# A graph attention layer whose segment scans move inside the sums of the chunk before

### What does this kernel compute?

```python
edge_index = jnp.stack([src, dst])
x = _layernorm(x + _L0_gnn_ref(...))          # relations
x = _layernorm(x + _L1_gnn_ref(...))          # first attention layer
x = _layernorm(x + _L2_gnn_ref(...))          # two attention layers
x = _layernorm(x + _L3_gnn_ref(...))          # last attention layer

def _L1_gnn_ref(x, W, a_src, a_dst, edge_W, edge_b, bias, edge_attr, edge_index):
    h = (x @ W.T).reshape(n, H, D)
    src, dst = (edge_index[0], edge_index[1])
    h_src = h[src]
    h_dst = h[dst]
    alpha = jnp.einsum('ehd,hd->eh', h_src, a_src) + jnp.einsum('ehd,hd->eh', h_dst, a_dst)
    enc = jax.nn.relu(edge_attr @ edge_W.T + edge_b).reshape(-1, H, D)
    alpha = alpha + jnp.sum(enc * h_dst, axis=-1)
    alpha = jnp.where(alpha >= 0, alpha, 0.2 * alpha)
    amax = jax.ops.segment_max(alpha, dst, num_segments=n)
    ex = jnp.exp(alpha - amax[dst])
    denom = jax.ops.segment_sum(ex, dst, num_segments=n)
    attn = ex / jnp.maximum(denom[dst], 1e-10)
    out = jax.ops.segment_sum(h_src * attn[..., None], dst, num_segments=n)
    return out.reshape(n, H * D) + bias
```

### What was edited?

The first attention layer gets a function of its own, `attribute_edges`; the other three keep `attention_edges`, where only what served the attributes is taken out. In the new function:

- The logits are made two chunks ahead instead of one, so those of chunks 0 and 1 come before the first sum, and the last two chunks carry none.
- The head of chunk k+1 is cut into five steps on VectorE and four on TensorE. They stand inside chunk k's sums, one step a turn, from turn 4 on (`SCANS_AT`). The Exp of its weights stands in turn 8 of ScalarE.
- Three sum banks rotate instead of four. The bank that this frees holds the scans; the destination rows have two banks with one tile in each, and VectorE multiplies tile by tile.
- The first column of the one-hots, which the head made by a comparison and a matmul, is loaded once for all chunks.

```diff
+    SUMS = STEP - 1
+        sum_ps = [bank(f"sum_ps{i}") for i in range(SUMS)]
+        row_ps = [bank("row_ps0"), bank("row_ps1")]
+        weight_ps = bank("weight_ps")
+        scan_ps = bank("scan_ps")
+        enc_ps = bank("enc_ps")
...
+            def destination_row(turn, j, window):
+                n = turn * STEP + j
+                if n >= 2:
+                    pe.wait_ge(products_made, n - 1)
+                if j == SUMS:
+                    tile_terms(turn, j, window).then_inc(terms_done, 1)
+                pe.matmul(row_ps[n % 2][:, 0:FEAT], hot_f[:, turn % 2, j * P:(j + 1) * P],
+                          nt[:, bass.ds(window, 1), 0:FEAT].rearrange("p a f -> p (a f)"),
+                          start=True, stop=True).then_inc(dst_done, 1)
...
+            scans = [turn_logits_over, hand_ends_over, hand_entries_back, turn_tops_back]
+            def chunk(k, i, half):
+                logits_too = k + 2 < CHUNKS
+                pe.wait_ge(weights_made, k * 2 + 2)
+                for t in range(TURNS):
+                    turn = k * TURNS + t
+                    ahead = turn + 2 * TURNS
+                    if logits_too:
+                        turn_loaded(ahead)
+                        of = turn_windows(ahead)
+                    pe.wait_ge(hot_in[t % RING], 16 * (turn // RING + 1))
+                    for j in range(STEP):
+                        n = turn * STEP + j
+                        pe.wait_ge(weighted, n + 1)
+                        pe.wait_ge(sum_taken, n + 1)
+                        if not is_last(k) and t == 0 and j < SUMS:
+                            pe.wait_ge(terms_taken, (k + 1) * STEP + n % SUMS + 1)
+                        if logits_too and j < SUMS:
+                            tile_terms(ahead, n % SUMS, of[n % SUMS])
+                        pe.matmul(sum_ps[n % SUMS][:, 0:width], onehot[:, t % RING, j, :],
+                                  rows[:, half, t * STEP + j, 0:width], start=True, stop=True).then_inc(sum_made, 1)
+                        if not is_last(k) and j == 0 and SCANS_AT < t <= SCANS_AT + len(scans):
+                            scans[t - SCANS_AT - 1](k + 1)
+                        if logits_too:
+                            if t == 0 and j == 1:
+                                pe.wait_ge(terms_taken, (k + 2) * STEP)
+                            destination_row(ahead, j, of[j])
+                            if j < 2:
+                                encodings(ahead, j)
...
+            scans = [logits, local_scans, linked_scans, take_entries, subtract_tops]
+                    for j, window in enumerate(pair[t % 2 * STEP:(t % 2 + 1) * STEP]):
+                        v.wait_ge(sum_made, tile + (j + 1 + AHEAD))
+                        v.wait_ge(sum_taken, tile + (j + SUMS))
+                        a = acc[:, bass.ds(window, 1), 0:width].rearrange("p a f -> p (a f)")
+                        v.tensor_tensor(a, a, sum_ps[(tile + j) % SUMS][:, 0:width], ALU.add).then_inc(sum_taken, 1)
+                        if t < TURNS - 1:
+                            weigh(k, (t + 1) * STEP + j)
+                        elif not is_last(k):
+                            weigh(k + 1, j)
+                        if logits_too and j:
+                            logit_product(ahead, j - 1)
+                        elif logits_too and t:
+                            logit_product(ahead - 1, STEP - 1)
+                            logit_sums(ahead - 1)
+                        if not is_last(k) and j == 1 and SCANS_AT <= t < SCANS_AT + len(scans):
+                            scans[t - SCANS_AT](k + 1)
+                if logits_too:
+                    take_terms(k + 2)
+                    logit_product((k + 3) * TURNS - 1, STEP - 1)
+                    logit_sums((k + 3) * TURNS - 1)
+                    add_destinations(k + 2)
+                if not is_last(k):
+                    rescale(k + 1)
...
+            edges = attribute_edges if kind == "edge" else attention_edges
+            edges(nc, f'att{n}', cst, kind, heads, d, dram, g, rows, acc, nt, dram[rest], bias, then)
```

More of the change, by code:

```diff
@@ L63 @@
 WEIGH = 1
+SCANS_AT = 4
 assert TURNS % RING == 0
@@ L1399, in attention_edges @@
     own_edge = kind in ("self", "elu")
-    with_attr = kind == "edge"
     width = ROW + 1 if own_edge else FEAT + heads
-    CHAIN = 22 + (2 if own_edge else 0) + (1 if with_attr else 0) + (1 if own_edge else 0)
+    CHAIN = 22 + (2 if own_edge else 0) + (1 if own_edge else 0)
     with ExitStack() as ctx:
@@ L1440, in attention_edges @@
         assert heads * CHUNK <= FALL_AT and SCAN_TILES * Q <= ROW_AT and ROW_AT + 2 * Q <= COL_AT
[L1441 to L1450, removed]
         if following:
             w_sb = g["w_sb"]
-            w_att = encoded[:, 0, :].rearrange("p (a f) -> p a f", a=2) if with_attr else sb("w_att", [P, 2, FEAT])
-            w_prod = prod[:, :, :].rearrange("p (i k) f -> p i k f", i=2) if with_attr else sb("w_prod", [P, 2, 2, FEAT])
+            w_att = sb("w_att", [P, 2, FEAT])
+            w_prod = sb("w_prod", [P, 2, 2, FEAT])
             w_in = sem("w_in")
@@ L1462, in attention_edges @@
         cleared = sem("cleared")
-        weights_in = sem("weights_in")
-        weights_split = sem("weights_split")
         masks_in = sem("masks_in")
@@ L1470, in attention_edges @@
         turn_in = [sem(f"turn_in{i}") for i in range(RING)]
[L1471 to L1477, removed]
         vec = sem("vec")
@@ L1518, in load_turn @@
                 sp.dma_start(hot_t[:, at, :], dram["hot_t"][bass.ds(turn * P, P), :]).then_inc(turn_in[at], 16)
[L1520 to L1523, removed]
             def load_breaks(k, half):
@@ L1541, in _ @@
                 .then_inc(bias_in, 16)
-            if with_attr:
-                sp.dma_start(prod[0:3, 0, :], d["L1_gnn_edge_W"]).then_inc(weights_in, 16)
-                sp.dma_start(prod[3:4, 0, :], d["L1_gnn_edge_b"].rearrange("(a f) -> a f", a=1)).then_inc(weights_in, 16)
             for t in range(RING):
@@ L1549, in _ @@
                 load_weights(sp, d, following, w_sb, w_att, w_in)
[L1550 to L1560, removed]
             for t in range(TURNS):
@@ L1564, in _ @@
                 load_turn(t + RING, t % RING)
-                if with_attr:
-                    attributes_used(t)
             def turn_summed(k, t):
@@ L1574, in turn_summed @@
                     load_turn(turn + (TURNS + RING), t % RING)
-                if with_attr and not is_last(k):
-                    attributes_used(turn + TURNS)
             def chunk(k, half):
@@ L1615, in _ @@
             pe.sem_inc(sum_made, AHEAD)
-            pe.sem_inc(dst_done, 4)
-            if with_attr:
-                pe.wait_ge(weights_in, 16 * (2 + 9))
             if following and kind != "elu":
@@ L1638, in _ @@
             held = [None]
[L1640 to L1654, removed]
             def first_terms():
@@ L1659, in first_terms @@
                     pe.wait_ge(turn_in[t % RING], 16 * (t // RING + 1))
-                    if with_attr:
-                        pe.wait_ge(hot_f_made, t + 1)
                     of = turn_windows(t, t * STEP)
@@ L1665, in first_terms @@
                     mm.then_inc(terms_done, 1)
-                    if with_attr:
-                        for b in range(2):
-                            destination_rows(t, b, of)
             first_terms()
@@ L1709, in chunk @@
                         pe.wait_ge(turn_in[t % RING], (k * 2 + (t // RING + 3)) * 16)
-                        if with_attr:
-                            pe.wait_ge(hot_f_made, turn + TURNS + 1)
                     pe.wait_ge(hot_in[t % RING], (k * 2 + (t // RING + 1)) * 16)
@@ L1722, in chunk @@
                                   rows[:, half, t * STEP + j, 0:width], start=True, stop=True).then_inc(sum_made, 1)
-                        if with_attr and terms_too and j % 2 == 1:
-                            destination_rows(turn + TURNS, j // 2, of)
             each_chunk(pe, chunk)
@@ L1729, in _ @@
         def _(act):
[L1730 to L1750, removed]
             def chunk(k, i, half):
@@ L1765, in chunk @@
                     .then_inc(weights_made, 1)
-                if with_attr and not is_last(k):
-                    encode_chunk(k + 1)
             each_chunk(act, chunk)
@@ L1774, in _ @@
             v.sem_inc(z_ready, 1)
-            if with_attr:
-                v.sem_inc(enc_used, 2)
-                v.sem_inc(part_made, 1)
             v.memset(acc[:, :, :], 0.0).then_inc(cleared, 1)
@@ L1782, in _ @@
             windows = Windows(v, f"{tag}_v", g["tile_win"])
[L1783 to L1786, removed]
             if following:
@@ L1792, in _ @@
             slot = g["dst_slot"]
[L1794 to L1813, removed]
             def chunk(k, i, half):
@@ L1826, in chunk @@
                 s.settled(v)
-                if with_attr:
-                    v.wait_ge(part_made, (k + 1) * TURNS + 1)
```

(16 more changed lines are left out.)

453 lines of the change are left out of this document (added).

### Where does the old version spend its time?

How to read it: one execution, slowest core, us unless ns; L and a number is a source line. 1 busy time by engine, 2 the same in 40 slices (tenths; PEclk the granted TensorE clock), 3 DMA queues, 4 the chain that set the end, 5 groups by cost and what they waited for, 6 DMA issues and landing times. The chain is left out here.

```text
span 4644.9 us, 61721 instructions
## 1 busy us (share of the span) xinstructions
PE 3232.4 (70%) x12590; PEld 1912.7 (41%) x12590; DVE 3286.2 (71%) x8279; ACT 815.5 (18%) x1743; POOL 2717.3 (59%) x2783
## 2 busy tenths in 40 slices
PE   8999899997666664877877555665366565366563
PEld 3344455554444452544544333332233332233342
DVE  6599766665655555988888667777477777477777
ACT  2311100000665652222222100000200000200000
POOL 5000177776777756645542577773477773677774
PEclk9999999998887886988988777777677777677776
DMA  6422366666666665544545466664466663566664
GB/s 211 146 95 91 113 205 202 203 197 185 206 195 196 191 160 157 162 129 136 155 129 123 133 183 178 193 194 99 125 193 196 182 183 94 156 202 196 181 193 105
DMA packets 425454, 762.99 MB, mean 164 GB/s; under 512 B 87256, under 2 KB 243607, under 8 KB 425019
## 3 DMA queue, kind: packets, MB, share of 16 engines
q0 software_dynamic: 127872, 354.77, 29.0%
q1 hardware_dynamic: 282662, 352.19, 23.1%
q10 hardware_dynamic: 14610, 52.65, 2.8%
HBM read 582.01 MB, written 177.23 MB: 163 GB/s over the span
## 5 line engine op out<-in xcount | busy, mean ns | idle before, releaser
L642 POOL DMA_INDIRECT rows<-dram_nodes,src_idx x1760 | 1685.0, 957 | 843.4 <-issue 486.7
L1721 PE MATMUL att_sum_ps<-rows,att_onehot 128*128 128x265 f32 (+1 forms) x3520 | 1162.7, 456 | 12.8 <-DVE rows L1914 9.0
L1929 DVE TENSOR_TENSOR acc<-acc,att_sum_ps 128x265 f32 (+1 forms) x1760 | 745.7, 424 | 191.5 <-PE att_sum_ps L1721 158.2
L840 POOL DMA_INDIRECT fwd_rows<-dram_rel_table_f,fwd_idx x440 | 433.2, 985 | 577.2 <-ACTq L679 443.4
L1914 DVE TENSOR_TENSOR rows<-rows,att_weight_ps 128x256 f32<-128x256 f32 x1760 | 716.7, 413 | 13.2 <-ACT att_weight_ps L1762 12.4
L1721 PEld LDWEIGHTS att_sum_ps<-rows,att_onehot 128*128 128x128 f32 x3520 | 584.1, 207 | 175.7 <-issue 56.8
L840 POOL DMA_INDIRECT bwd_rows<-dram_rel_table_b,bwd_idx x440 | 421.8, 959 | 149.6 <-issue 126.2
L1626 PE MATMUL att_sum_ps<-att_nt_part,att_hot_t 128*128 x1760 | 315.0, 185 | 267.4 <-DVE rows L1914 136.6
L898 PE MATMUL bwd_sum_ps<-bwd_rows,bwd_onehot 128*128 128x257 f32 x880 | 290.9, 484 | 182.0 <-DMA bwd_rows<-dram_rel_table_b,bwd_idx 164.9
L1626 PEld LDWEIGHTS att_sum_ps<-att_nt_part,att_hot_t 128*128 128x128 bf16 x1760 | 176.9, 101 | 562.5 <-issue 504.0
L335 PE MATMUL group_out_ps<-group_w_f,rel_xt 128*128 128x512 f32 x800 | 374.0, 601 | 14.7 <-ACT rel_stage L415 7.0
(11 more groups left out here) (276 smaller groups left out, 3999.9 us busy)
## 6 DMA issues: line engine op xcount, KB each, us to landing
att_onehot<-dram_hot SPq DMA_DIRECT2D x440, 256.0 KB
att_hot_t<-dram_hot_t SPq DMA_DIRECT2D x440, 128.0 KB
dram_rel_table_f<-rel_stage ACTq DMA_DIRECT2D x100, 512.0 KB, 2.6
dram_rel_table_b<-rel_stage SPq DMA_DIRECT2D x100, 512.0 KB
dram_hot<-bwd_hot SPq DMA_DIRECT2D x110, 256.0 KB
rows<-dram_nodes,src_idx POOLq DMA_INDIRECT x1760
dram_hot_t<-bwd_hot_t SPq DMA_DIRECT2D x110, 128.0 KB
dram_nodes<-nt SPq DMA_DIRECT2D x20, 660.0 KB
```

What stands on the lines that cost most here:

```text
L642: gp.indirect_dma_start(out=rows[:, k % 2, t * STEP + j, 0:width], out_offset=None, in_=table, in_offset=bass.IndirectOffsetOnAxis(ap=idx[ ...
L840: gp.indirect_dma_start(out=rows[:, at * STEP + j, 0:FEAT], out_offset=None, in_=table, in_offset=bass.IndirectOffsetOnAxis(ap=idx[:, tile ...
L1721: pe.matmul(sum_ps[j][:, 0:width], onehot[:, t % RING, j, :], rows[:, half, t * STEP + j, 0:width], start=True, stop=True).then_inc(sum_ma ...
L1929: v.tensor_tensor(a, a, sum_ps[j][:, 0:width], ALU.add).then_inc(sum_taken, 1)
```

### What were the times without the change?

| | before |
|---|---|
| median of the runs | 4640.1 us |
| the profiled execution: its own time | 4646.68 us |
| its span | 4644.9 us |
| mean granted TensorE clock | 0.827 |
| PE busy | 3232.4 us (70%) |
| VectorE (DVE) busy | 3286.2 us (71%) |
| ScalarE (ACT) busy | 815.5 us (18%) |
| GpSimd (POOL) busy | 2717.3 us (59%) |
| first and last encoding of attributes | 1793.2 and 2544.1 us |
| first and last logits completed by L1829 | 1831.7 and 2548.1 us, 11 chunks |
| first instruction of the next stage on DVE (L1311) | 2592.8 us |

### What was predicted before the run?

The prediction took the first attention layer to be bound by VectorE. Its terms, -80 + 8 + 9 + 5 + 34 = -24 us and a little more back from the slow clock, gave 4614 us, range 4580 to 4645.

### Did it help?

Slower: a run takes 2.5% more time than it did.

The changed kernel takes 4756.07 us (four runs, 4748.74 to 4766.42) against 4640.85 us (four runs, 4639.82 to 4641.61). The ratio is 1.0251, 95% interval 1.0239 to 1.0263: it is slower by 115 us, where 27 us less were forecast. The profiled execution grew by 104.5 us (span 4749.4 after 4644.9).

The account below looks back on a forecast made before the run.

Parts of the forecast that it names:

- idle time of the heads, filled by interleaving: VectorE's idle time between chunks, estimated at 90 us over eleven chunks, 8 us each; ten heads move, so about 80 us go.
- logits two chunks ahead: Before the first sum, a second chunk of logits costs about 33 us; chunk 9 sheds some 25 us: 8 us lost.
- products of one tile, and what of the wait is left: On VectorE, products of one tile for two cost about 0.1 us more a turn, 9 us.
- residual and attribute loads: Residual rows have only the short last chunk to arrive and take their bias; attribute loads stand behind masks: 5 us.
- row wait: On TensorE, tile n's destination row waits for the product of tile n-2, ahead of tile n+1's sum: 34 us together.
- The step that failed: A turn's reduction or scan step hides the wait; turns without a step, five of ten in nine chunks, lose 0.75 us.
- the way from product to product: Weight load, row, sum, then addition, weighing and product: some 2.75 us, where VectorE has 2.0 us of work for two tiles.
- The third of the three sum banks: Three sum banks in the first attention layer: said to cost nothing beside the wait for products.
- The strongest way to the other side: Scan steps stall TensorE too, the wait costs 1.1 us in all 90 turns: 99 us for the 34, about 4681 us.
- The chance of 0.14 for slower: Whole kernel: chances given as faster 0.72, within 0.2% 0.14, slower 0.14.

### Why was the prediction wrong?

The prediction was 4614 us, slightly faster; the kernel took 4756 us. It named the right mechanism and gave it the wrong size: it priced a wait of TensorE for a product of VectorE at 34 us, and it cost 82. The main cause of the measured outcome is this wait. A destination row is written into one of two PSUM banks that hold one tile each; the row of tile n may be written only when VectorE has multiplied the row of tile n-2, and the row stands ahead of the sum of tile n+1 in TensorE's order. In the kernel before each bank held two tiles, and TensorE waited 0.8 us for products where it now waits 109.8. Put alone into the kernel before, these tile-wise rows cost 110 us (4746.4 against 4636.8). With the product of a tile moved one tile earlier, and nothing else, the changed kernel fell from 4756.1 to 4665.5 us (ratio 1.0251 to 1.0059), and TensorE's wait for products to 40.1 us.

Term by term, over the edge work of the layer (108.8 us by the last addition):

| term | forecast | measured |
|---|---|---|
| idle time of the heads, filled by interleaving | -80 | -37.8 (chunks 0 to 8, product moved: 676.1 us with the head in a block, 638.3 with the steps inside) |
| logits two chunks ahead | +8 | +33.2 (63.0 - 29.3 - 0.5) |
| products of one tile, and what of the wait is left | +9 | +31.4 (644.7 us before, 676.1 with product moved and head in a block) |
| residual and attribute loads | +5 | not apart; inside the others |
| row wait | +34 | +82.0 (638.3 us with the product moved, 720.3 in the changed kernel) |

The last column adds up to 108.8. It is a path through four kernels: the kernel before, the one with the product moved and the head in a block, the one with the product moved alone, and the changed kernel. The times are those of chunks 0 to 8, each from one trace. By another order the parts differ, as the first two points show. "Product moved" is the changed kernel with the product of a tile moved from the next tile into its own; "head in a block" is it with the scan steps taken out of the sums and put behind them.

1. The step that failed: "A turn's reduction, or a scan step, hides it; the turns without a step, five of ten in nine chunks, lose 0.75 us." For plain turns the size was near: in chunk 3 with the head in a block most even turns take 6.01 us, and about 5.3 with the product moved too, 0.7 us less, and of the odd ones most lose 1.0 (6.68 against 5.68). In part that is luck: the terms named for the way from product to product (0.2, 0.5, 0.8 and 1.1 us) add up to 2.6 us and not to 2.75, and measured it is 2.52. With no step inside at all the wait costs 61.4 us in nine chunks (737.5 us with the head in a block, 676.1 with the product moved too), already nearly twice the 34. But the turns with a step lose as well, and more: in chunk 3 the changed kernel takes 10.06 us, and 8.08 with the product moved, in turn 5, 10.24 against 8.09 in turn 6, 9.21 against 7.39 in turn 7. So a step does not hide the wait. It holds back the product that TensorE waits for, and the 61.4 us become 82.0.

The changed kernel, timeline at the scans of turn 5:

```profile
2189.24 0.42 DVE L2235 TENSOR_TENSOR att_prod<-att_row_ps,att_encoded 128x256 f32<-128x256 f32 x1
2189.58 1.20 DVE L2278 TENSOR_TENSOR_SCAN att_scan_a<-att_breaks,att_scan_ps 80x512 f32<-80x512 bf16 x1
...
2190.33 0.61 PE L2137 MATMUL att_sum_ps<-rows,att_onehot 128*128 128x264 f32 x2
...
2193.07 0.42 DVE L2235 TENSOR_TENSOR att_prod<-att_row_ps,att_encoded 128x256 f32<-128x256 f32 x1
...
2193.63 0.20 PE L2041 MATMUL att_row_ps<-att_nt_part,att_hot_t 128*128 x1 [2.69 <-DVE att_prod L2235]
...
2193.75 1.22 PE L2057 MATMUL att_row_ps<-nt,att_hot_f 128*128 x2
...
2195.00 1.23 PE L2137 MATMUL att_sum_ps<-rows,att_onehot 128*128 128x264 f32 x2
...
2196.37 0.43 DVE L2370 TENSOR_TENSOR acc<-acc,att_sum_ps 128x264 f32 x1 [1.89 <-PE att_sum_ps L2137]
```

While VectorE scans, TensorE makes one sum (2190.33) and then stands for 2.69 us, since the product that it needs comes behind the step, at 2193.07. Its next row and sum take 1.22 and 1.23 us, where the ones before took 0.69 and 0.61, and VectorE then idles for 1.89 us. TensorE's clock in turns 5 to 8 of this chunk is 0.81 of full speed, and 1.00 in turns 0 to 4: it falls to its lower level, 1.2 GHz, in that standstill (0.50 from 2193.0 us). The Trainium skill, "TensorE: Matmul & The Clock Gate", section "What's actually happening", says that "the default state is throttled, and activity releases the throttle"; the trace agrees in that the clock fell while TensorE stood. It does not bear out that activity alone brings it back: in the logits of chunk 0 TensorE was busy 22.20 of 22.20 us at a granted clock of 0.50, and the measurement decides.

With the product one tile earlier, the same place of the timeline of that kernel:

```profile
2229.01 0.42 DVE L2235 TENSOR_TENSOR att_prod<-att_row_ps,att_encoded 128x256 f32<-128x256 f32 x1
2229.10 0.61 PE L2137 MATMUL att_sum_ps<-rows,att_onehot 128*128 128x264 f32 x2
2229.34 1.21 DVE L2278 TENSOR_TENSOR_SCAN att_scan_a<-att_breaks,att_scan_ps 80x512 f32<-80x512 bf16 x1
...
2230.92 0.69 PE L2137 MATMUL att_sum_ps<-rows,att_onehot 128*128 128x264 f32 x2
...
2232.16 0.43 DVE L2370 TENSOR_TENSOR acc<-acc,att_sum_ps 128x264 f32 x1
...
2233.17 0.42 DVE L2370 TENSOR_TENSOR acc<-acc,att_sum_ps 128x264 f32 x1
...
2233.39 1.21 PE L2057 MATMUL att_row_ps<-nt,att_hot_f 128*128 x2 [1.04 <-DVE att_prod L2235]
...
2234.17 0.41 DVE L2370 TENSOR_TENSOR acc<-acc,att_sum_ps 128x264 f32 x1
```

Two sums are made ahead of and during the scans (2229.10, 2230.92), and the three additions behind them (2232.16, 2233.17, 2234.17) start without idleness; in the changed kernel one sum was made, and the third addition had to wait 1.89 us. The clock falls here too, in a gap of 1.04 us (the row behind it takes 1.21 us), so it is the sum made in advance, and not a higher clock at this place, that spares VectorE the wait.

A third row in the free half of a row bank might have lengthened the lead; such a layout was not tried. The Trainium skill, "PSUM — Partial Sum Buffer", section "PSUM bank collisions raise a hardware error", asks that PSUM be guarded by bank and quadrant of partitions, or simply by bank, and not by address. No run here shows this.

2. "Ten heads move inside the sums, so about 80 us go." Measured are 37.8 us with the product moved, 4.2 us a chunk and not 8. The 8 us are about what can be had where nothing else is late: the nine chunks with the steps inside take 68.2 to 74.3 us, and with the head in a block about 75.1, so the best gains 6.9; chunk 3 (72.4 us) would take 67.1, an estimate, without the 5.3 us by which its turn 1 is longer. Two things took it back. Beside the long row wait the interleaving brought only 17.2 us in nine chunks (737.5 us with the head in a block, 720.3 in the changed kernel), by point 1. And with the product moved TensorE waits 18.8 us in all for attributes, whose loads stand in the queue behind 32 loads of masks and breaks (11.9 us of issuing); in turn 1 of chunk 3, 10.98 us long there, it waits 4.30 us at once. In the changed kernel this wait is 2.8 us. That this costs the rest is argued from the waits; no run moved those loads.

3. "The second [chunk of logits] costs about 33 us ... while chunk 9 sheds ... some 25 us: 8 us lost." Chunk 9 shed 29.3 us, near enough. The second chunk of logits took 54.1 us, and the sums began 63.0 us later, since the logits of chunk 0 ended 7.1 us later too and the first head took 1.7 us more, both at nothing in the forecast. Between the two chunks TensorE stands for 4.92 us, behind VectorE's reading of the terms, and 10.95 us pass from the last reduction of one to the first of the other (1836.09 and 1847.04 us in the timeline); then five turns at the low clock take 5.56 us each, where one takes 3.67 at the high clock. Windows of the kernel after, in chunk 0's logits, first at the low and then at the high clock:

```profile
1794.60:1816.80 22.20, 22.20 (x66) 10.82 (x64) 11.67 (x20) 7.21 (x13) 16.72 (x18) 0.50 0.52 143
1824.00:1836.00 12.00, 10.47 (x50) 5.35 (x49) 9.27 (x17) 5.82 (x10) 9.10 (x10) 1.00 0.55 157
```

The forecast took the pace of one mixed stretch for the second and left the gap between the chunks out.

4. "Products of one tile for two cost about 0.1 us more a turn": 5.27 against 5.13 in plain even turns, as said; but odd turns take 5.68, and turn 0 after a head 8.5 against 6.2. In sum 3.5 us a chunk instead of 1. Little of that is still the row wait: with the product moved and the head in a block TensorE waits 2.5 us for products in the nine chunks. VectorE is busy 17.0 us longer there (576.2 after 559.2) and idle 14.4 us longer (99.9 after 85.5). Some of its waits belong to those two edits and not to the change: 11.8 us for encoded attributes (2.3 in the kernel before), which the changed kernel does not have, and 10.6 us for ScalarE's factor in the head. So the 31.4 and the -37.8 are firm only as their sum, -6.4 us: 638.3 us with the product moved against 644.7 before.

5. "The third of the three sum banks costs nothing beside that": three sum banks put alone into the kernel before took 4637.0 us, beside 4636.8. Beside one-tile rows a chunk took 81.9 us with four sum banks as with three, though those two kernels differ in more than that.

6. The strongest way to the other side was the right one: it said that the scan steps would stall TensorE too and priced the wait at 1.1 us in all 90 turns. Measured are 82.0 / 90 = 0.91 us; the 1.1 was not worked out there. Its time, 4681 us, was too low because the other terms missed: the interleaving by 42 us, the logits ahead by 25 and the one-tile products by 22. The chance of 0.14 for slower was far too small: the prediction's own sum had the way from product to product at 2.75 us for 2.0 us of work and let a step hide it without following TensorE through one.

### What carries over to other kernels?

When buffers of two items become buffers of one, draw the whole ring from release to release through both engines' order of instructions, and compare it with the work in between; where it is longer, every turn pays. Work that is moved into such a ring lengthens it, so a gap that is filled in one engine opens in the other: put what releases a buffer ahead of the inserted work. Here moving one kind of instruction a tile earlier, at equal banks and counts, was worth 82 us in nine chunks; the whole interleaving had brought 17. Even so no kernel here beat the one before (4665.5 us at best, beside 4636.8).

### What was not expected of the hardware?

TensorE can stay at its low clock while it is busy without a break in the records: in the logits of chunk 0 it was busy 22.20 of 22.20 us at a granted clock of 0.50. The same work there took 5.56 us a turn, and 3.67 us once the clock was up. When it rose differed between kernels with the same instructions in this stretch: with the scans as a block behind the sums the granted clock was 0.82 from 1837 to 1890 us and the first addition came at 1896.9 us, and in the changed kernel it was 0.65 from 1836 to 1890 and the first addition came at 1910.8. The changed kernel also spreads more from run to run (4748.7 to 4766.4 us) than the kernel before (4639.8 to 4641.6).
